# Own scatter indices and no weight pieces in the last step of the last group, later z transposes, three norm chains in a cross attention with routed experts

## The edit

- The last group's indices get their own tile, `places_last`, and no longer wait for the earlier scatters.
- In the last group the weight pieces 3 to 7 are split one step earlier (3 in step 4, 4 and 5 in step 5, 6 and 7 in step 6), and step 7 has none. All eight scatters of group 6 stand in step 7 of group 7.
- In the tail of attention the second copies of the last group's `z` rows are made by ScalarE, and beta is added by VectorE behind the tables; GpSimd keeps the numbers and the scatter. SyncE stores its padding rows ahead of the last `x2`.
- The z transposes of step 4 stand behind that step's projections, on TensorE, on ScalarE and in the order of the PSUM banks.
- The 8 groups of the final norm are taken as 2, 3 and 3 in three chains instead of 4 and 4, and the first two groups are scaled by gamma ahead of the third chain.

```diff
+TAIL = (2, 3, 3)
+TAIL_TILES = max(TAIL) * GB
 SPLIT_STEPS = {0: [0], 1: [1], 2: [2], 5: [3], 6: [4, 5], 7: [6, 7]}
+SPLIT_STEPS_LAST = {0: [0], 1: [1], 2: [2], 4: [3], 5: [4, 5], 6: [6, 7]}
+ALL_PICKS = [(b, k) for b in range(GB) for k in range(2)]
...
-        if gate and m == Z_STEP:
-            order += ["z0", "z1"]
         if gate and m == LOGITS_STEP:
             order.append("logits")
         if gate and m == RANK_STEP:
             order.append("rank")
         if ahead or m < CX_STEP:
             order += [f"q{m}", f"k{m}", f"v{m}"]
+        if gate and m == Z_STEP:
+            order += ["z0", "z1"]
...
             store_z(NG - 1)
+            pad(sp, 0, E // 2)
             store_x2(NG - 1)
-            pad(sp, 0, E // 2)
...
-                        scatter(g - 1 if isinstance(g, int) else pool.snap(g - 1), SCATTER_STEPS[m])
+                        scatter(g - 1 if isinstance(g, int) else pool.snap(g - 1), ALL_PICKS if is_last(g) else SCATTER_STEPS[m])
...
-                    for n in SPLIT_STEPS.get(m, ()):
+                    for n in (SPLIT_STEPS_LAST if is_last(g) else SPLIT_STEPS).get(m, ()):
                         split(g, n)
...
             turn(NG - 1)
-            for m in range(RANK_STEP):
-                if m in SCATTER_STEPS:
-                    scatter(NG - 2, SCATTER_STEPS[m])
-            pool.wait_ge(norm_ready, NG + 2)
-            second_rows(NG - 1)
-            add_beta(NG - 1)
-            scatter(NG - 1, [(b, k) for b in range(GB) for k in range(2)])
+            number(NG - 1)
+            pool.wait_ge(second_ready, 1)
+            pool.wait_ge(z_ready, NG)
+            scatter(NG - 1, ALL_PICKS)
             pool.wait_ge(scattered, 16 * 2 * GB * NG)
...
+            act.wait_ge(norm_ready, NG + 2)
+            for b in range(GB):
+                last = nc.scalar.activation(z_last[:, b, 1, 0:D], x2[:, b, :], ACT.Identity,
+                                            scale=rstd[:, GB + b:GB + b + 1], bias=shift[:, GB + b:GB + b + 1])
+            last.then_inc(second_ready, 1)
             routed_tokens_out(NG)
...
-                if not is_first(last):
+                if not is_first(last) and not is_last(last):
                     dve.wait_ge(scattered, (16 * 2 * GB) * last)
-                nc.vector.tensor_copy(places[:, :, :], place_f[:, :, :]).then_inc(places_ready, 1)
+                nc.vector.tensor_copy(places_of(last)[:, :, :], place_f[:, :, :]).then_inc(places_ready, 1)
...
             link(nc.vector.tensor_scalar(tables.b2_at[:, :], half[:, :], float(D), None, ALU.mult))
+            dve.wait_ge(second_ready, 1)
+            nc.vector.tensor_tensor(x2[:, :, :], x2[:, :, :], beta_all[:, :].unsqueeze(1).to_broadcast([P, GB, D]),
+                                    ALU.add).then_inc(beta_added, 1)
...
-                    if m == Z_STEP and not is_first(g):
-                        transpose_routed(g)
                     if m == LOGITS_STEP and not is_first(g):
                         gate(g)
...
                         project(g, m)
+                    if m == Z_STEP and not is_first(g):
+                        transpose_routed(g)
...
             scale(0)
             scale(1)
-            for g in range(NG):
+            for g in range(TAIL[0]):
+                finish(g)
+            scale(2)
+            for g in range(TAIL[0], NG):
                 finish(g)
```

More of the change, by code:

```diff
@@ L51 @@
 CONSTS = 10
-TAIL = NG // 2 * GB
+TAIL = (2, 3, 3)
+TAIL_TILES = max(TAIL) * GB
+assert sum(TAIL) == NG
 TILE_BITS = 7
@@ L306, in attention @@
         place_f = sb("place_f", [P, GB, 2])
-        places = sb("places", [P, GB, 2], U32)
+        places, places_last = sb("places", [P, GB, 2], U32), sb("places_last", [P, GB, 2], U32)
         gap, odds, p_best = sb("gap", [P, GB]), sb("odds", [P, GB]), sb("p_best", [P, GB, 2])
@@ L340, in attention @@
         x2_stored, z_stored, scattered = sem("x2_stored"), sem("z_stored"), sem("scattered")
+        second_ready = sem("second_ready")
         numbered, tables_ready = sem("numbered"), sem("tables_ready")
@@ L362, in earlier, with places_of @@
             return (f"{letter}{(m - by) % NM}{end}", 1 if m < by else 0)
+        def places_of(g):
+            return places_last if is_last(g) else places
         def z_of(g):
@@ L581, in scatter @@
                     pool.indirect_dma_start(
-                        out=routed_in, out_offset=bass.IndirectOffsetOnAxis(ap=places[:, b, k:k + 1], axis=0),
+                        out=routed_in, out_offset=bass.IndirectOffsetOnAxis(ap=places_of(g)[:, b, k:k + 1], axis=0),
                         in_=z_of(g)[:, b, k, :], in_offset=None).then_inc(scattered, 16)
@@ L707, in turn @@
                         probs_out(g, m)
-                    if m == Z_STEP and not is_first(g):
-                        routed_tokens_out(g)
                     if m == CX_STEP and not is_first(g):
@@ L713, in turn @@
                         projected(g, m)
+                    if m == Z_STEP and not is_first(g):
+                        routed_tokens_out(g)
             context_hi(-1)
@@ L1140, in experts @@
         gamma_all = sb("gamma_all", [P, D])
-        stats, mv = sb("stats2", [P, TAIL, 6]), sb("mv2", [P, TAIL, 2])
-        tmp = sb("tmp2", [P, 2 * TAIL])
-        rstd, shift = sb("rstd", [P, 2, TAIL]), sb("shift", [P, 2, TAIL])
+        stats, mv = sb("stats2", [P, TAIL_TILES, 6]), sb("mv2", [P, TAIL_TILES, 2])
+        tmp = sb("tmp2", [P, 2 * TAIL_TILES])
+        rstd, shift = sb("rstd", [P, NG * GB]), sb("shift", [P, NG * GB])
         h_ps, ht_ps = psum("h_ps", [P, 2, 512]), psum("ht_ps", [P, 2, 4, P])
@@ L1281, in _ @@
             high_hidden(SLOTS - 1)
[L1283 to L1289, removed]
+            for g in range(NG):
+                act.wait_ge(norm_ready, [n for n in range(len(TAIL)) if sum(TAIL[:n]) <= g][-1] + 1)
+                for b in range(GB):
+                    one, at = sum_all[:, g, b, :], g * GB + b
+                    n = nc.scalar.activation(one, one, ACT.Identity, scale=rstd[:, at:at + 1], bias=shift[:, at:at + 1])
+                n.then_inc(normed, 1)
         @block.vector
@@ L1342, in scale @@
             def scale(i):
-                for n in range(NG // 2):
-                    dve.wait_ge(sum_in[i * (NG // 2) + n], 16)
+                first, count = sum(TAIL[:i]), TAIL[i]
+                for n in range(count):
+                    dve.wait_ge(sum_in[first + n], 16)
                     for b in range(GB):
-                        last = nc.vector.bn_stats(stats[:, n * GB + b, :], sum_all[:, i * (NG // 2) + n, b, :])
+                        last = nc.vector.bn_stats(stats[:, n * GB + b, :], sum_all[:, first + n, b, :])
                 link(last)
-                for b in range(TAIL):
+                for b in range(count * GB):
                     last = nc.vector.bn_aggr(mv[:, b, :], stats[:, b, :])
                 link(last)
-                rsqrt_and_shift(nc, link, mv, tmp, rstd[:, i, :], shift[:, i, :]).then_inc(norm_ready, 1)
+                at = slice(first * GB, (first + count) * GB)
+                rsqrt_and_shift(nc, link, mv[:, 0:count * GB, :], tmp, rstd[:, at], shift[:, at]).then_inc(norm_ready, 1)
                 dve.wait_ge(norm_ready, i + 1)
```

## The program it belongs to

```python
x = x + attention(layernorm(x), ctx_768)             # Wq, Wk, Wv, Wo, bo; 16 heads of 64
z = layernorm(x)
logits = z @ Wg + bg
top2_vals, top2_idx = top_k(logits, 2)
combine = softmax(top2_vals) on top2_idx, 0 elsewhere
y = gelu(z @ W1[e] + b1[e]) @ W2[e] + b2[e]          # for every expert e: 256 -> 1024 -> 256
out = x + layer_norm(z + sum over e of combine[e] * y[e], gamma, beta)
```

## Baseline

| what | value |
|---|---|
| median of 3 runs | 1212.05 us (1209.43 to 1213.29) |
| the profiled execution's own time | 1210.67 us |
| its span in the trace | 1208.9 us |
| busy share: PE, DVE, POOL, ACT | 87%, 56%, 52%, 48% |
| chain of work that ended last | PE 34%, DMA 7%, DVE 2%, issue 1% |
| first transposes of the expert stage | start at 660.54 us |
| last row sum of the experts issued, first load of the tail issued | 1151.84 us, 1155.55 us |
| first and last store of the output issued | 1179.97 us, 1187.97 us |

### Its profile

The page is one execution under the profiler, slowest core; times in us unless marked ns, Lnnn a source line. Parts: engine busy times, 40 slices in busy tenths (PEclk is TensorE's granted clock), DMA queues, the critical chain, the costliest instruction groups (busy, mean ns, idle before and its releaser), DMA issues. The chain is left out here.

```text
span 1208.9 us, 27610 instructions
## 1 busy us (share of the span) xinstructions
PE 1049.0 (87%) x8003; PEld 915.8 (76%) x8004; DVE 676.7 (56%) x1582; ACT 581.7 (48%) x1417; POOL 623.5 (52%) x871
## 2 busy tenths in 40 slices
PE   0799999999999999999931999999999999999900
PEld 0688788888878888887730899998889999999800
DVE  4455576666667575676733555555545555555562
ACT  2467566665666656666500343434334443434322
POOL 2445667687676868767625234343333434334402
PEclk9999999999999999999965999999999999999955
DMA  9115234342534535234354527236546263622147
GB/s 278 53 53 192 88 127 171 122 157 88 176 137 138 174 89 180 78 132 148 110 199 148 170 36 185 53 63 176 143 133 158 39 165 85 172 58 42 27 148 139
DMA packets 95863, 152.08 MB, mean 126 GB/s; under 512 B 12752, under 2 KB 63312, under 8 KB 95824
## 3 DMA queue, kind: packets, MB, share of 16 engines
q1 hardware_dynamic: 68240, 115.50, 28.6%
q0 software_dynamic: 14448, 21.96, 9.9%
q10 hardware_dynamic: 13136, 14.12, 4.2%
HBM read 86.33 MB, written 65.22 MB: 125 GB/s over the span
## 5 line engine op out<-in xcount | busy, mean ns | idle before, releaser
L588 POOL TENSOR_TENSOR probs<-probs,row_rec 128x512 f32<-128x512 f32 x128 | 132.6, 1043 | 128.5 <-DVE row_rec L796 128.5
L1248 ACT ACTIVATE hid<-hid 128x512 f32<-128x512 f32 x142 | 89.8, 632 | 172.4 <-DVE hid L1311 172.4
L859 DVE TENSOR_REDUCE neg_max<-s_ps 128x4 f32<-128x512 f32 x128 | 82.4, 686 | 157.3 <-PE s_ps L977 157.1
L1369 PE MATMUL yo_ps<-w_hi,hT_hi 128*128 x568 | 165.1, 291 | 2.9 <-issue 1.7
L674 ACT ACTIVATE probs<-s_ps,neg_max 128x128 f32<-128x128 f32 x512 | 147.7, 387 | 38.8 <-DVE neg_max L859 38.8
L1371 PE MATMUL yo_ps<-w_hi,hT_lo 128*128 x568 | 159.5, 281 | 0.0
L1370 PE MATMUL yo_ps<-w_lo,hT_hi 128*128 x568 | 159.2, 280 | 0.0
L200 POOL TENSOR_TENSOR cells<-cells 128x1 f32<-128x1 f32 x194 | 38.0, 196 | 224.0 <-DVE y L1318 98.7
L1243 ACT ACTIVATE hT_hi<-ht_ps 128x512 fp32r<-128x512 f32 x142 | 77.2, 595 | 118.6 <-PE ht_ps L1406 118.6
L1197 POOL DMA_INDIRECT sum_dram<-y,token x71 | 113.2, 1594 | 40.0 <-issue 32.2
L1311 DVE TENSOR_TENSOR hid<-h_ps,b_all 128x512 f32<-128x512 f32 x142 | 98.2, 691 | 60.1 <-PE h_ps L1371 42.6
(11 more groups left out here) (182 smaller groups left out, 2646.9 us busy)
## 6 DMA issues: line engine op xcount, KB each, us to landing
stage<-in_L_ffn_W SPq DMA_DIRECT2D x16, 1024.0 KB, 6.4
w_split<-piece_hi SPq DMA_DIRECT2D x64, 256.0 KB, 2.2
w_split<-piece_lo SPq DMA_DIRECT2D x64, 256.0 KB, 2.4
w_hi<-w_split SPq DMA_DIRECT2D x32, 512.0 KB
w_lo<-w_split SPq DMA_DIRECT2D x32, 512.0 KB
tile<-routed_in ACTq DMA_DIRECT2D x69, 129.0 KB, 2.1
tokens<-in_x SPq DMA_DIRECT2D x8, 512.0 KB, 3.6
x_bo<-in_x SPq DMA_DIRECT2D x8, 512.0 KB, 3.8
```

The lines of the kernel that those rows point to most:

```text
L588: pool.tensor_tensor(probs[:, m % 2, a, :, :], probs[:, m % 2, a, :, :], row_rec[:, a, :].unsqueeze(2).to_broadcast([P, GB, P]), ALU.mult) ...
L859: nc.vector.tensor_reduce(neg_max[:, a, :], s_ps[:, a, :, :], AX_X, ALU.max, negate=True).then_inc(maxed, 1)
L1248: nc.scalar.activation(hid[:, 512 * a:512 * a + 512], hid[:, 512 * a:512 * a + 512], ACT.Gelu).then_inc(h_ready, 1)
L1369: mm(out, a_hi, b_hi, start=start, stop=False)
```

## Measured

The kernel needs nearly the same time, 0.47% more.

The changed kernel takes 1217.62 us (median of 11 runs, 1214.70 to 1218.68); the kernel before took 1211.35 us beside it (11 runs, 1208.32 to 1213.29). The ratio is 1.0047, with a 95% interval of 1.0037 to 1.0058: a loss of about 6 us.

A forecast was written before the change was run, and what follows sets the result against it. It took TensorE as the bound in attention's eight groups, with the end of the last group deciding. An expert stage some 10 us late less 1.5 us in the tail gave about 8 us lost: 1220 us, between 1212 and 1227.

The forecast's parts named there:

- the gain of the later z transposes: Step 4 of seven attention groups: TensorE's 1.12 us wait goes, q's bank wait comes; 0.9 us net each, about 6 us.
- The wait moves in front of the product: Last group: GpSimd's wait for piece 4's store precedes step 7's product, ending near 625; product at 631, 28 us later.
- the 5.4 us won in earlier groups: Gain of the later z transposes in the six groups before the last, subtracted from the expert stage's lateness.
- From the product to the indices: Last group: 24.7 us as before plus 3 us for a slower TensorE clock; indices near 659, 19 us late.
- From the indices to the expert stage: End of attention: second rows and beta leave GpSimd, scatters follow at once instead of 3.3 us later; 16 us late.
- The wait of 12.00 us for the scatters of the group before: Ahead of the last group's indices, ending at 639.70 in the kernel before; claimed to be gone.
- The tail: Output stores: first about 6 us earlier than 1179.97, third near 1184 after a third norm chain; 1.5 us won.
- The sum: Whole kernel: expert stage some 10 us late less 1.5 us won in the tail, about 8 us lost.
- The way to the other side: Last group: piece 4 stored in time, so 12.0, 3.3, 5.4 us and the tail are won; about 1190 us; faster 0.08.

## Looking back

### Why the prediction was right in the outcome, and where it erred

The main cause of the loss is the place of two weight pieces in GpSimd's list. The change splits pieces 6 and 7 of the last group in step 6, ahead of the multiplication of step 7's probabilities. The split of piece 6 needs the buffer of piece 4, and SyncE stores piece 4 only behind the load of the first expert's weights. So in the changed kernel GpSimd waited 29.10 us, the product ran at 619.16 us instead of 600.98, and with it attention's last output, the last routing and the start of the expert stage were late. Three runs show it: with the two pieces back in step 7 and all else changed the kernel took 1191.87 us, beside 1214.84 us for the kernel before; with the pieces left in step 6 and the stores of pieces 4 and 5 put ahead of the load it took 1188.53 us; with the earlier splits alone in the kernel before it took 1229.78 us. Without the held product the change would have gained about 2%, or 21 to 24 us; with it, it lost 0.5%.

The prediction of 1220 us, slower, between 1212 and 1227, said this, and the 1217.62 us measured lie in that range. One of its steps failed, the gain of the later z transposes, and several sizes were off. Point by point:

- *The wait moves in front of the product.* It said that GpSimd would resume near 625 us, less the 5.4 us won in earlier groups, so near 619.6, and need 6 us for two splits and the product. It resumed at 615.30 and needed 5.9 us. The mechanism was right. The 4 us between are the mis-sized z term below: the load of the first expert starts 11.6 us earlier than before (579.87 instead of 591.51), where the prediction had 7.1, and its end, which the wait hangs on, moves with it.
- *GpSimd did not go round the wait.* The product, which could run near 589 us, as the run with the pieces back in step 7 shows, stood 30 us behind a split that had nothing to do with it. By the Trainium skill, "PSUM — Partial Sum Buffer", section "Engine vs sequencer instructions", the queues of ScalarE, VectorE and GpSimd are strict first in, first out; the trace agrees.
- *The z transposes: the step that failed.* The change puts TensorE's transposes of the normalised rows `z` behind the projections of the step, so that TensorE no longer waits there for GpSimd's rows. The prediction said that the projection of q would then take the PSUM bank that VectorE empties with `oT_lo`, half a microsecond too late, and so counted 0.9 us net in each of seven groups, 6 us. The order of the banks changes with the transposes: counted four banks back, q now takes the bank of the v projection of the step before, which ScalarE had emptied by 560.64 us, and only k takes the bank of `oT_lo`. In the trace q starts at 563.72 us, in the very moment in which `oT_lo` starts, and waits for nothing. The whole wait was won: with the later transposes alone the kernel took 1202.66 us beside 1213.14, 10.7 us or 1.5 us a group. The trace of the kernel before has nearly all of it, as TensorE's wait for the `z` rows of line 539 (us in total, times):

```profile
PE ring L1043: 9.0, 7
```

- *From the product to the indices* the prediction added 3 us for a slower TensorE to the 24.7 us of the kernel before; the trace has 26.2 us (621.20 to 647.38), so the slower clock and what else changed cost 1.5 us. The windows of the changed kernel show the clock. The columns are the stretch, its length, the busy time and number of instructions of PE, PEld, DVE, ACT and POOL, the granted clock, the DMA share and GB/s:

```profile
588.00:617.00 29.00, 2.12 (x32) 1.77 (x30) 3.69 (x13) 2.35 (x7) 1.61 (x2) 0.60 0.50 163
617.00:623.00 6.00, 2.75 (x12) 2.47 (x13) 0.00 (x0) 1.19 (x2) 5.46 (x7) 0.50 0.47 180
623.00:626.00 3.00, 3.00 (x27) 2.61 (x26) 0.00 (x0) 0.01 (x1) 2.39 (x3) 0.70 0.37 124
626.00:630.00 4.00, 3.05 (x24) 2.84 (x24) 1.51 (x3) 0.59 (x1) 3.09 (x4) 1.00 0.29 102
```

  After the idle 29.30 us TensorE runs at 0.50 of its clock, the lower level of 1.2 GHz, and is back at 1.00 for the second half of the last projections. The Trainium skill says that an idle TensorE drops to 1.2 GHz ("TensorE: Matmul & The Clock Gate", section "What's actually happening"); the trace agrees.
- *From the indices to the expert stage* it wanted 3.3 us less than the 20.84 us of the kernel before (639.70 to 660.54), because GpSimd no longer makes the second copies of the `z` rows nor adds beta ahead of the scatters; the trace has 19.24 us, 1.6 us less. The first scatter follows the indices after 1.04 us instead of 3.46, but from the issue of the last scatter to the first load of the expert stage it is 4.25 us instead of 3.41. There SyncE waits 1.8 us for the scatters, where it waited 0.5 us before. Its waits in the changed kernel (us in total, times, longest):

```profile
SPq L489 <- DMA routed_in<-pads: 2.2, 1, 2.2
SPq L490 <- DMA routed_in<-tokens,places_last: 1.8, 1, 1.8
```

- *The wait of 12.00 us for the scatters of the group before* is gone, as forecast, but no run shows that the indices' own tile did it. In the kernel before six of those scatters stood behind the late splits of pieces 6 and 7. With the earlier splits alone, and the tile shared as before, the indices came at 661.12 us without a wait; with the stores put ahead of the load the last of these scatters was issued at 602.98 us, 14 us ahead of the indices.
- *The tail*, from the last row sum to the end, was to win 1.5 us. It had the first store of the output 5.6 us earlier (predicted 6) and the third 32.4 us after the last row sum (predicted 1184 - 1151.84 = 32.2), but the end came only 0.6 us earlier. The size was off, not the mechanism: the two early stores had left the queue before the third came, and from about 1188.8 to 1192.2 us no DMA moved anything.
- *The sum.* An expert stage 6.1 us late instead of 10, 0.9 us more inside that stage, and 0.6 instead of 1.5 us won in the tail make 6.4 us on the trace, where the prediction had 8. For the 0.9 us the runs show no cause; over the seven traces that stretch takes 489.5 to 493.1 us. That the total came so close is in part luck, as errors cancelled: up to the product the prediction was 4.4 us too late, from there to the indices 1.5 us too long, and from the indices to the expert stage 1.7 us too short.
- *The way to the other side* was stated as piece 4 stored in time, with 1190 us. That is what the run with the stores put ahead of the load did: 1188.53 us. The make-up of its gain is another one: the prediction had 5.4 us from the z transposes, and these alone measured 10.7, so that of the 24.4 us (an estimate from the ratio 0.9799) some 14 are left for all other parts, where it had 16.8. No run separates those parts.

### What to carry to other kernels

Work moved to an earlier place in one engine's list brings its waits with it: before moving it, look up who ends its wait and where that instruction stands in the other engine's list, for if the other list has a long load in front, everything behind the moved work waits for the load. Here the cure was two stores put ahead of the load of the first expert's weights, which nothing was waiting for yet: worth 30 us, estimated from the ratios of 1.0047 without and 0.9799 with it. When the order of use of a ring of buffers changes, count anew which buffer each user takes over; a wait read from the old order may not exist in the new one.

### What the runs showed of the hardware that was not expected

The tail's stores, which add to the output in memory, gained little from an earlier start: after the last row sum the first of eight went out 5.6 us earlier, the last 2.3 us later, and the end came 0.6 us earlier. Back to back, these eight stores of 512 KB kept the DMA engines busy for 90% or more of the time at about 210 GB/s in the kernel before, where the loads of the sum just ahead of them moved 318 to 418 GB/s at about the same share. So the eight need about 20 us of the DMA engines (an estimate, 4.19 MB at 210 GB/s), and in the changed kernel a gap of 3.5 us, from about 1188.8 to 1192.2 us, lies between the second and the third.

Transfers at the end of attention landed later where more of them were issued at the same time. In the kernel with the stores ahead of the load, the stores of pieces 6 and 7, the last `z` rows and `x2`, the padding rows and the scatters were all issued between 617 and 630 us. A scatter took 7.5 us to land (median) instead of 4.1 us in the changed kernel, the padding rows 6.3 and 6.9 us instead of 3.3 and 3.5, and from the indices to the expert stage it took 24.0 us (617.43 to 641.40) against 19.2. That the meeting of the transfers makes this difference is argued from these times; no run moves them apart.
